# Value rows for the level table: one DRAM round trip cut into three

## The chip, the cores and the metric

The kernel runs on one core of one Trainium2 chip. The metric is the device time of one execution in microseconds. The engines are TensorE (PE; PEld is its weight load), VectorE (DVE), ScalarE (ACT), GpSimd (POOL) and SyncE (SP, here the engine that issues nearly all DMAs). Each engine works through its own program in order; semaphores tie the programs together.

## The reference

For 32 batches of 256 tokens and 128 features: a layer norm, an attention with decay and level weights, and a mixture of 8 experts (top 1), added to the input. The part that matters here:

```python
g = -softplus(x @ Wg.T + bg);  G = cumsum(g, axis=1)
lam = softplus((x @ Wdl.T).reshape(b, t, H, LV) + Lparam)
logdecay = G[t] - G[s]                      # per head, for s <= t
lamw = lam[t, level(t - s)]                 # level 0: s == t, level l: t - s in [2^(l-1), 2^l)
A = scores * exp(logdecay) * lamw
y = A @ v
```

`lamw` and `logdecay` both belong to the exponent if the logarithm of `lam` is taken: A = scores * exp(G[t] + ln lam[t, level(t-s)] - G[s]). The kernel computes the first two terms by a matrix product with a constant table.

## The kernel before

The work goes in bodies, one per batch b (0 to 31); the expert stage stands between batch 15 and batch 16 (about 328 to 480 us). In a body each engine does the attention of batch b and prepares batch b + 1. The order in each engine is written out by hand; there is no scheduler. In a body TensorE does, in order: the last weighted sum of the batch before (`weigh(b - 1, 2)`, L716), the table product of the first unit (`arguments(b, k, 0)`, L688), scores and `u` (L582 to L584), the table product of the two other units, and the products that prepare the next batch. Bodies 4 to 14 also send normalised rows to their expert slots: GpSimd issues six indirect DMAs each (L1480), and SyncE loads expert weights in bodies 4 to 11. These are called sending bodies in the text below, and those that do neither quiet ones.

The table product multiplies `level` (117 rows, constant zeros and ones) with `val`, 117 rows by 8 heads by 258 positions in 16-bit floats. Its first 108 rows (`VR`) are the logarithms of `lam` for 6 query offsets q, 2 parts p and 9 levels l: part 0 is the value rounded to 16 bits (the high values), part 1 the rest (the low values). The next 3 rows are the gates' sums in three parts, and the last 6 a constant mask. The values are computed with levels and heads along the partitions and must become rows of `val`, so they go through DRAM:

- ScalarE writes the high values into `p2` (`value_high`, L924; semaphore `vhigh_done`).
- VectorE subtracts to get the low values (`parts`, L1153; `part_step`).
- GpSimd makes the gates' three parts in `pg` (`gate_parts`, L1453 to L1461; `gpart_step`). This is ready well before the values.
- SyncE (`value_rows`) writes `p2` to DRAM (L491), then `pg` (L493), waits for both on one semaphore `vsent` (L497), and reads both back into `val` (L497, L499; `vrows`). A wait on `arg_full` keeps the reads behind the last product that uses the old `val`.
- TensorE waits for `vrows` at the first table product of the next body.

SyncE's body is `value_rows(b + 1)`, then expert weights or the zeroing of expert rows, then the store of the batch before, then the load of the rows for the next result. Before the first body it runs `value_rows(0)`, and right behind it loads more rows and columns of x (`tiles`, `columns`, L428 and L432). The router product of body 0 (L611) waits for `columns(2)`, semaphore `xT_in2`.

Of the kernel before, what the change touches and what calls it, by code (L numbers as in the profile page):

```python
# [28 lines left out]
F16 = mybir.dt.float16  # L29
# [4 lines left out]
H = 8  # L34
LV = 9
TW = 6
TA = -(-T // TW)
TP = TA * TW
NPL, NPG = 2, 3
# [46 lines left out]
def level_constants():  # L86


    d = np.arange(TW)[:, None] + (E0 - np.arange(LW)[None, :])
    lvl = np.where(d <= 0, 0, np.floor(np.log2(np.maximum(d, 1))).astype(int) + 1)  # L90
    m = np.zeros((KR, LW), np.float32)
    for q in range(TW):
        for p in range(NPL):
            for l in range(LV):
                m[(q * NPL + p) * LV + l] = (d[q] >= 0) & (lvl[q] == l)
    m[VR:GR] = np.array([G_SCALE, 1.0, 1.0])[:, None]
    m[GR:] = G_SCALE * (d < 0)
    causal = np.zeros((TW, H, TP), np.float32)
    for q in range(TW):
        causal[q, :, q::TW] = BIG  # L100
    return {
        "c_level": f16_bits(m), "c_causal": f16_bits(causal.reshape(TW, H * TP)),
        "c_before": bf16_bits(np.triu(np.ones((P, P), np.float32), 1)), "c_all": bf16_bits(np.ones((P, P), np.float32)),
        "c_eid": bf16_bits(np.tile(np.arange(E, dtype=np.float32), (P, 1))), "c_kP": np.tile(P * np.arange(NT, dtype=np.float32), (P, 1)),
        "c_tile": np.tile(np.arange(ST, dtype=np.float32), (P, 1)),
        "c_ident": np.eye(P, dtype=np.float32),
    }


def build(nc, a, out):  # L110
    ctx = ExitStack()
    with ctx:
# [6 lines left out]
        def sem(name):  # L119
            return ctx.enter_context(nc.semaphore(name))  # L120
# [249 lines left out]
        vhigh_done = sem("vhigh_done")  # L370
        part_step = sem("part_step")
        gpart_step = sem("gpart_step")
        vsent = sem("vsent")
        vrows = sem("vrows")
        arg_full = sem("arg_full")
        exp_done = sem("exp_done")
# [32 lines left out]
        x_dram = a["x"].rearrange("(n p) d -> p n d", p=P)  # L409
        out_dram = out.rearrange("(n p) d -> p n d", p=P)  # L410
        rows_dram = nc.dram_tensor("rows_by_slot", (ST * P, XW), F32, kind="Internal").ap()
        v_dram = nc.dram_tensor("values_by_level", (TW, NPL, VC, TP), F16, kind="Internal").ap()
        g_dram = nc.dram_tensor("gates_by_part", (NPG, H, T), F16, kind="Internal").ap()
        y_dram = nc.dram_tensor("y_by_slot", (ST * P, D), F32, kind="Internal").ap()
        rows_tiles = rows_dram.rearrange("(n p) d -> p n d", p=P)
# [3 lines left out]


        W_IN = 7 * 16
        VROWS = 32

        @block.sync
        def _(sp):
# [61 lines left out]

            def value_rows(c):

                sp.wait_ge(part_step, c + 1)  # L490
                sp.dma_start(v_dram.rearrange("q p v t -> v (q p) t"), p2[:].rearrange("v q p t -> v (q p) t")).then_inc(vsent, 16)  # L491
                sp.wait_ge(gpart_step, NGS * c + NGS)
                sp.dma_start(g_dram.rearrange("p h t -> h p t"), pg[GP:ZR]).then_inc(vsent, 16)  # L493
                if not (isinstance(c, int) and c == 0):
                    sp.wait_ge(arg_full, 3 * c)
                sp.wait_ge(vsent, 32 * c + 32)
                sp.dma_start(val[0:VR].rearrange("r h t -> r (h t)"),  # L497
                             v_dram.rearrange("q p (l h) t -> (q p l) (h t)", h=H)).then_inc(vrows, 16)
                sp.dma_start(val[VR:GR, :, 0:T], g_dram).then_inc(vrows, 16)  # L499

            sp.wait_ge(const_set, CONSTS)
# [338 lines left out]
        def _(act):  # L840
# [79 lines left out]
            def value_high(c):  # L920
                act.wait_ge(lnlam_done, c + 1)
                if not (isinstance(c, int) and c == 0):
                    act.wait_ge(vsent, 32 * c)
                nc.scalar.copy(owned(0), by_q).then_inc(vhigh_done, 1)  # L924

            def z_out(b, part):
# [128 lines left out]
        def _(dve):  # L1055
# [92 lines left out]
            def parts(c, first=False):  # L1148

                dve.wait_ge(vhigh_done, c + 1)  # L1150
                if not first:
                    dve.wait_ge(vsent, 32 * c)
                nc.vector.tensor_tensor(owned(1), by_q, owned(0), ALU.subtract).then_inc(part_step, 1)  # L1153

            def gates_out(b, k):
# [266 lines left out]
        def _(pool):  # L1422
# [23 lines left out]
            def gate_parts(c):  # L1446

                pool.wait_ge(scan_done, c + 1)
                if not (isinstance(c, int) and c == 0):
                    pool.wait_ge(vsent, 32 * c)  # L1450
                g, rest = gsum[GP:ZR, :], grest[GP:ZR, :]
                const = lambda n: consts[GP:ZR, n:n + 1].broadcast_to([H, T])
                nc.gpsimd.tensor_tensor(pg[GP:ZR, 0, :], g, const(4), ALU.mult).then_inc(gpart_step, 1)  # L1453
                pool.wait_ge(gpart_step, NGS * c + 1)
                nc.gpsimd.tensor_tensor(rest, pg[GP:ZR, 0, :], const(5), ALU.mult).then_inc(gpart_step, 1)
                pool.wait_ge(gpart_step, NGS * c + 2)
                nc.gpsimd.tensor_tensor(rest, g, rest, ALU.add).then_inc(gpart_step, 1)
                pool.wait_ge(gpart_step, NGS * c + 3)
                nc.gpsimd.tensor_tensor(pg[GP:ZR, 1, :], rest, const(6), ALU.add).then_inc(gpart_step, 1)
                pool.wait_ge(gpart_step, NGS * c + 4)  # L1460
                nc.gpsimd.tensor_tensor(pg[GP:ZR, 2, :], rest, pg[GP:ZR, 1, :], ALU.subtract).then_inc(gpart_step, 1)  # L1461
                pool.wait_ge(gpart_step, NGS * c + 5)
# [180 lines left out]
```

## Time and profile before

| | us |
|---|---|
| median of 3 runs | 781.32 (778.93 to 781.65) |
| profiled execution | 775.29 |
| its span | 773.3 |
| TensorE busy | 737.4 (95%) |
| VectorE busy | 559.4 (72%) |
| ScalarE busy | 548.5 (71%) |
| GpSimd busy | 498.3 (64%) |

The span runs from the first to the last instruction of the core. The rows further below come from this one profiled execution. Idle time of an engine counts only where it is the one that the end depends on; the chain of waits gives that order.

### The profile page before, as it was taken

Reading aid. Unit: us, or ns where it says so; the run is one execution under the profiler, and the core shown is the slowest. Engines: PE = TensorE matmul, PEld = TensorE weight load, DVE = VectorE, ACT = ScalarE, POOL = GpSimd, SP = SyncE. Lnnn points to the kernel's source line nnn. Section 1 sums busy time; section 2 is a strip of 40 time slices with the busy share of each in tenths; the row PEclk is TensorE's granted clock in tenths of the full one; section 3 lists DMA queues with packets and bytes.
Section 4 is the critical chain, followed back from the end, with each engine's and each line's share of the span. In section 5 each row is a group of like instructions: output and inputs, shape, how many; then the busy total and the mean of one; then the engine's idle time right before and its main releaser. Section 6 shows DMA issues by size and latency. Waiting matters only on the chain.

```text
span 773.3 us, 23837 instructions
## 1 busy us (share of the span) xinstructions
PE 737.4 (95%) x6939; PEld 670.7 (87%) x6940; DVE 559.4 (72%) x1315; ACT 548.5 (71%) x1643; POOL 498.3 (64%) x906
## 2 busy tenths in 40 slices
PE   5888999999999999999999999899999999999996
PEld 4677888888888899899999999799998999999995
DVE  5658998788888878855445553778778877787765
ACT  4677788888888887755555556577777777777664
POOL 1213448777777777447777775377777777777684
PEclk9999999999999999999999999999999999999999
DMA  6775446433333332232222221233333333333332
GB/s 243 250 201 138 111 113 178 123 113 109 116 109 109 110 90 85 79 104 71 68 67 68 66 69 41 56 90 101 91 88 92 92 94 103 98 88 101 99 111 60
DMA packets 104874, 81.11 MB, mean 105 GB/s; under 512 B 9480, under 2 KB 94973, under 8 KB 104323
## 3 DMA queue, kind: packets, MB, share of 16 engines
q1 hardware_dynamic: 100739, 72.11, 33.1%
q0 software_dynamic: 4096, 8.53, 3.7%
q8 instruction: 19, 0.31, 0.2%
q14 instruction: 20, 0.16, 0.1%
HBM read 45.74 MB, written 34.86 MB: 104 GB/s over the span
## 4 chain that ended last, share of the span: by engine, by line
PE 74%; DMA 9%; DVE 9%; ACT 3%; issue 3%; SPq 1%; DVEq 0%; ACTq 0%
PE acc L716 16%; PE arg L781 9%; PE misc L582 6%; PE arg L688 6%; PE misc L584 6%; PE misc L583 6%; DMA gates_by_part<-pg 5%; PE sc L582 5%; PE sc L584 4%; PE sc L583 4%; PE acc L791 4%; PE misc L791 4%; DMA val<-gates_by_part 4%; ACT expo L937 2%; DVE att L1168 1%
## 5 line engine op out<-in xcount | busy, mean ns | idle before, releaser
L937 ACT ACTIVATE expo<-arg,negG 128x128 f32<-128x128 f32 x768 | 208.4, 383 | 55.2 <-PE arg L688 53.2
L716 PE MATMUL acc<-u,att 128*128 128x128 f32 x1536 | 189.6, 277 | 0.1
L716 PEld LDWEIGHTS acc<-u,att 128*128 128x128 f32 x1536 | 179.3, 192 | 0.6 <-ACT logit L888 0.4
L1168 DVE TENSOR_TENSOR att<-sc,expo 128x512 f32<-128x512 f32 x192 | 123.3, 683 | 14.3 <-ACT expo L937 8.3
L1006 ACT ACTIVATE att<-arg,b1t 128x128 f32<-128x128 f32 x288 | 82.0, 368 | 61.3 <-PE arg L781 61.3
L847 ACT CAST z_p<-misc 128x512 fp32r<-128x512 f32 x128 | 75.0, 586 | 51.3 <-PE misc L584 43.6
L1121 DVE TENSOR_TENSOR z_p<-misc,z_p 128x512 fp32r<-128x512 f32 x128 | 85.2, 685 | 18.2 <-ACT z_p L847 17.9
L1444 POOL TENSOR_TENSOR idle<-idle 1x1 f32<-1x1 f32 x194 | 39.3, 203 | 90.9 <-ACT rstd L855 42.4
L582 PE MATMUL sc<-z_p,xT_p 128*128 128x512 f32 x192 | 82.3, 429 | 0.1
L688 PEld LDWEIGHTS arg<-val,level 117*128 117x128 f16 x2144 | 65.7, 97 | 17.1 <-issue 16.7
L781 PE MATMUL arg<-att,w1cur 128*128 128x128 f32 x576 | 77.3, 277 | 1.2
L582 PE MATMUL misc<-xT_p,m_p 128*128 128x256 f32 x256 | 76.9, 300 | 0.6 <-DVE z_p L1121 0.6
L584 PE MATMUL sc<-z_p,xT_p 128*128 128x512 f32 x192 | 76.6, 399 | 0.0
L583 PE MATMUL sc<-z_p,xT_p 128*128 128x512 f32 x192 | 76.2, 397 | 0.0
L688 PE MATMUL arg<-val,level 117*128 117x48 f16 (+2 forms) x2144 | 71.0, 186 | 4.9 <-DMA val<-gates_by_part 4.8
L1480 POOL DMA_INDIRECT rows_by_slot<-rowst,slotst x64 | 64.1, 1001 | 17.9 <-issue 17.6
L781 PEld LDWEIGHTS arg<-att,w1cur 128*128 128x128 f32 x576 | 69.9, 192 | 4.5 <-issue 4.5
L1492 POOL DMA_INDIRECT got<-y_by_slot,slotst x60 | 61.4, 1024 | 18.9 <-issue 18.9
L584 PE MATMUL misc<-xT_p,m_p 128*128 128x256 f32 x256 | 71.4, 279 | 0.0
L583 PE MATMUL misc<-xT_p,m_p 128*128 128x256 f32 x256 | 71.4, 279 | 0.0
L1453 POOL TENSOR_TENSOR pg<-gsum,consts 8x256 f16<-8x256 f32 x31 | 19.0, 611 | 64.3 <-DVE gsum L1146 59.6
L582 PE MATMUL misc<-n_p,xT_p 128*128 128x512 f32 x128 | 53.5, 418 | 3.8 <-ACT u L944 2.3
(169 smaller groups left out, 1663.7 us busy)
## 6 DMA issues: line engine op xcount, KB each, us to landing
values_by_level<-p SPq DMA_DIRECT2D x32, 435.4 KB
val<-values_by_level SPq DMA_DIRECT2D x32, 435.4 KB
rows_by_slot<-rowst SPq DMA_DIRECT2D x4, 1188.0 KB, 8.0
xs<-rows_by_slot SPq DMA_DIRECT2D x72, 66.0 KB, 1.8
y_by_slot<-got SPq DMA_DIRECT2D x72, 64.0 KB, 1.6
out<-base SPq DMA_DIRECT2D x32, 128.0 KB, 1.9
w<-in_xT SPq DMA_DIRECT2D x2, 1024.0 KB, 8.3
wstage<-in_w SPq DMA_DIRECT2D x1, 2048.0 KB, 9.6
```

Of the source, the lines that this page charges most:

```text
L582: nc.tensor.matmul(dst, lhs(0), rhs(0), start=True, stop=False)
L583: nc.tensor.matmul(dst, lhs(0), rhs(1), start=False, stop=False)
L584: return nc.tensor.matmul(dst, lhs(1), rhs(0), start=False, stop=True)
L688: mm = nc.tensor.matmul(arg[:, half, :, t - at:end - at], level[:, x:x + P], val[:, :, t:end], start=(t == at), stop=True, skip_group_chec ...
L716: mm = nc.tensor.matmul(acc[:, qt, :], att[:, n, h, :], u[:, ks, h * D:(h + 1) * D], start=(h == 0 and n < 2), stop=(h == H - 1 and n != 1))
L781: mm = nc.tensor.matmul(arg_bank[q % 2][:, t * P:(t + 1) * P], w1cur[:, q % 2, t * P:(t + 1) * P], xfT[:, q % 2, :], start=True, stop=True)
L847: nc.scalar.copy(dst, src).then_inc(high_done, 1)
L937: ins = nc.scalar.activation(expo[:, m, h, :].rearrange("p (a c) -> p a c", a=2), arg[:, :, h, :], ACT.Exp, bias=negG[:, k, ks, h:h + 1])
L1006: ins = nc.scalar.activation(hT[:, q % 2, t * P:(t + 1) * P], arg_bank[q % 2][:, t * P:(t + 1) * P], ACT.Silu, bias=b1t[:, bass.ds(e, 1), t])
L1121: nc.vector.tensor_tensor(dst, src, as_f32(hi), ALU.subtract).then_inc(misc_used, 1)
L1168: nc.vector.tensor_tensor(att[:, n, 4 * half:4 * half + 4, :], sc[:, half], expo[:, m, 4 * half:4 * half + 4, :], ALU.mult).then_inc(mult_ ...
L1480: nc.gpsimd.indirect_dma_start(out=rows_dram, out_offset=bass.IndirectOffsetOnAxis(ap=slotst[:, q:q + 1], axis=0), in_=rowst[:, q, :], in_ ...
```

## The change

The values' part index p becomes the outer index in DRAM and in the table's rows, so that the high values form one contiguous block (54 rows) and the low ones another. `value_rows` then makes three round trips, each with a semaphore of its own: high values written when ScalarE is done with them, low values when VectorE is, gates as before; each read waits only for its own write. The engines that overwrite `p2` or `pg` for the next batch wait for the one write that reads what they overwrite. The number of increments that TensorE waits for per body grows from 32 to 48, as there are three reads.

```diff
-                m[(q * NPL + p) * LV + l] = (d[q] >= 0) & (lvl[q] == l)
+                m[(p * TW + q) * LV + l] = (d[q] >= 0) & (lvl[q] == l)
...
-        vsent = sem("vsent")
+        vsent = [sem(f"vsent{p}") for p in range(NPL)]
+        gsent = sem("gsent")
...
-        v_dram = nc.dram_tensor("values_by_level", (TW, NPL, VC, TP), F16, kind="Internal").ap()
+        v_dram = nc.dram_tensor("values_by_level", (NPL, TW, VC, TP), F16, kind="Internal").ap()
...
-        VROWS = 32
+        VROWS = 48
...
             def value_rows(c):
 
+                def write(p):
+                    sp.dma_start(v_dram[p].rearrange("q v t -> v q t"), p2[:, :, p, :]).then_inc(vsent[p], 16)
+
+                def read(p):
+                    sp.wait_ge(vsent[p], 16 * c + 16)
+                    sp.dma_start(val[p * VR // NPL:(p + 1) * VR // NPL].rearrange("r h t -> r (h t)"),
+                                 v_dram[p].rearrange("q (l h) t -> (q l) (h t)", h=H)).then_inc(vrows, 16)
+
+                sp.wait_ge(vhigh_done, c + 1)
+                write(0)
                 sp.wait_ge(part_step, c + 1)
-                sp.dma_start(v_dram.rearrange("q p v t -> v (q p) t"), p2[:].rearrange("v q p t -> v (q p) t")).then_inc(vsent, 16)
+                write(1)
                 sp.wait_ge(gpart_step, NGS * c + NGS)
-                sp.dma_start(g_dram.rearrange("p h t -> h p t"), pg[GP:ZR]).then_inc(vsent, 16)
+                sp.dma_start(g_dram.rearrange("p h t -> h p t"), pg[GP:ZR]).then_inc(gsent, 16)
                 if not (isinstance(c, int) and c == 0):
                     sp.wait_ge(arg_full, 3 * c)
-                sp.wait_ge(vsent, 32 * c + 32)
-                sp.dma_start(val[0:VR].rearrange("r h t -> r (h t)"),
-                             v_dram.rearrange("q p (l h) t -> (q p l) (h t)", h=H)).then_inc(vrows, 16)
+                read(0)
+                read(1)
+                sp.wait_ge(gsent, 16 * c + 16)
                 sp.dma_start(val[VR:GR, :, 0:T], g_dram).then_inc(vrows, 16)
...
-                    act.wait_ge(vsent, 32 * c)
+                    act.wait_ge(vsent[0], 16 * c)
...
-                    dve.wait_ge(vsent, 32 * c)
+                    dve.wait_ge(vsent[1], 16 * c)
...
-                    pool.wait_ge(vsent, 32 * c)
+                    pool.wait_ge(gsent, 16 * c)
```

SyncE's order in a looped sending body before the change, from the values' write to the first expert weights (`p` stands for `p2`, ISA and REGISTER_ALU rows are waits and register work, in brackets the semaphores waited for):

```order
L491 DMA values_by_level<-p 72x12x258 [waits part_step]
L492 ISA
L493 DMA gates_by_part<-pg 8x3x256 [waits gpart_step]
L495 REGISTER_ALU
L496 ISA [waits arg_full]
L497 DMA val<-values_by_level 108x2064 [waits vsent]
L499 DMA val<-gates_by_part 3x8x256
L456 ISA
L456 DMA wstage<-in_w 128x512
```

The same place of the changed kernel:

```order
L492 DMA values_by_level<-p 72x6x258 [waits vhigh_done]
L492 DMA values_by_level<-p 72x6x258 [waits part_step]
L503 ISA
L504 DMA gates_by_part<-pg 8x3x256 [waits gpart_step]
L506 REGISTER_ALU
L495 ISA [waits arg_full]
L496 DMA val<-values_by_level 54x2064 [waits vsent0]
L496 DMA val<-values_by_level 54x2064 [waits vsent1]
L510 DMA val<-gates_by_part 3x8x256 [waits gsent]
L457 ISA
L457 DMA wstage<-in_w 128x512
```

A write of half the values now stands ahead of the wait for `part_step`, and the two reads of 54 rows wait for one write each, where one read of 108 rows waited for everything.

SyncE at the program's start before the change, the first table and the loads behind it:

```order
L491 DMA values_by_level<-p 72x12x258 [waits part_step,const_set]
L493 DMA gates_by_part<-pg 8x3x256 [waits gpart_step]
L497 DMA val<-values_by_level 108x2064 [waits vsent]
L499 DMA val<-gates_by_part 3x8x256
L428 DMA xn_all<-in_x 128x12x128 [waits mn_full]
L432 DMA wstage<-in_xT 128x2048 x2
```

The same place of the changed kernel:

```order
L492 DMA values_by_level<-p 72x6x258 [waits vhigh_done,const_set]
L492 DMA values_by_level<-p 72x6x258 [waits part_step]
L504 DMA gates_by_part<-pg 8x3x256 [waits gpart_step]
L496 DMA val<-values_by_level 54x2064 [waits vsent0]
L496 DMA val<-values_by_level 54x2064 [waits vsent1]
L510 DMA val<-gates_by_part 3x8x256 [waits gsent]
L429 DMA xn_all<-in_x 128x12x128 [waits mn_full]
L433 DMA wstage<-in_xT 128x2048 x2
```

The loads of x stand behind six DMAs instead of four, the last of which now waits for the gates' write alone.

## Rows read from the trace of the kernel before

**Rows 1.** The page, busy time (share of the span) and instructions of each engine:

```profile
PE 737.4 (95%) x6939; PEld 670.7 (87%) x6940; DVE 559.4 (72%) x1315; ACT 548.5 (71%) x1643; POOL 498.3 (64%) x906
```

**Rows 2.** Waits of TensorE, whole span: waiting line, awaited; us in total, times, longest

```profile
PE arg L688 <- DMA val<-gates_by_part: 4.8, 9, 1.0
```

**Rows 3.** Waits of TensorE from 110 to 260 us

```profile
PE arg L688 <- DMA val<-gates_by_part: 3.2, 7, 0.8
PE misc L582 <- DVE xT_p L1121: 0.8, 1, 0.8
```

**Rows 4.** Waits of TensorE from 0 to 60 us

```profile
PE arg L688 <- DMA val<-gates_by_part: 1.0, 1, 1.0
```

**Rows 5.** Chain of waits in a sending body: start us, us, what

```profile
218.19 0.34 SPq L491
218.68 4.66 DMA gates_by_part<-pg
...
223.71 3.54 DMA val<-gates_by_part
227.38 0.75 PE arg L688 x23
```

**Rows 6.** Chain of waits in a quiet body

```profile
570.76 3.57 PE acc L716 x32
574.33 0.58 PE arg L688 x23
```

**Rows 7.** SyncE's issues in that quiet body: start us, us, engine, line, operation

```profile
565.33 0.34 SPq L491 DMA_DIRECT2D values_by_level<-p  x1
565.81 0.39 SPq L493 DMA_DIRECT2D gates_by_part<-pg  x1
569.79 0.31 SPq L497 DMA_DIRECT2D val<-values_by_level  x1
570.14 0.75 SPq L499 DMA_DIRECT2D val<-gates_by_part  x1
```

**Rows 8.** Stretches there: us, busy (x) by engine; TensorE clock, DMA share, GB/s

```profile
566.10:569.20 3.10, 3.10 (x28) 3.01 (x27) 1.56 (x3) 2.20 (x6) 1.95 (x4) 1.00 0.65 169
569.20:570.60 1.40, 1.40 (x15) 1.40 (x13) 1.40 (x4) 0.51 (x1) 1.40 (x3) 1.00 0.00 0
570.60:573.30 2.70, 2.70 (x27) 2.70 (x26) 2.57 (x6) 1.58 (x4) 1.67 (x3) 1.00 0.64 194
```

**Rows 9.** SyncE's issue of the values' write in three other bodies

```profile
107.53 0.33 SPq L491 DMA_DIRECT2D values_by_level<-p  x1
...
273.19 0.33 SPq L491 DMA_DIRECT2D values_by_level<-p  x1
...
726.31 0.33 SPq L491 DMA_DIRECT2D values_by_level<-p  x1
```

**Rows 10.** ScalarE's high values, at the start and in the quiet body

```profile
16.25 1.07 ACT L924 CAST p<-lnlam 72x258 f16<-72x258 f32 x1
...
562.70 1.11 ACT L924 CAST p<-lnlam 72x258 f16<-72x258 f32 x1
```

**Rows 11.** Waits of SyncE, whole span

```profile
SPq L491 <- DVE p L1153: 211.7, 31, 12.5
```

**Rows 12.** A sending body as a stretch; order PE, PEld, DVE, ACT, POOL

```profile
236.40:255.20 18.80, 18.16 (x178) 16.33 (x177) 15.24 (x41) 15.69 (x48) 14.70 (x25) 1.00 0.38 112
```

**Rows 13.** SyncE's issues at the start

```profile
19.18 0.32 SPq L491 DMA_DIRECT2D values_by_level<-p  x1
...
25.36 1.90 SPq L432 DMA_DIRECT2D wstage<-in_xT  x2
```

**Rows 14.** TensorE at the start; in brackets idle time before and what ended it

```profile
27.61 0.81 PE L688 MATMUL arg<-val,level 117*128 117x48 f16 x23 [0.98 <-DMA val<-gates_by_part]
...
34.17 1.06 PE L611 MATMUL acc<-wstage,gate 128*32 128x512 f32 x8 [1.24 <-issue]
```

**Rows 15.** A stretch of the start, columns as in rows 8

```profile
28.10:31.40 3.30, 3.30 (x18) 2.63 (x14) 1.61 (x5) 2.91 (x10) 1.34 (x3) 0.50 1.10 355
```

**Rows 16.** The page, DMA issues: KB each, median us from issue to landing

```profile
gate<-in_gate SPq DMA_DIRECT2D x1, 4.0 KB, 2.1
```

## The prediction

> **What bounds the kernel now.** I read the busy shares first, then the waits of TensorE, then the chain of waits in three places, then SyncE's issues and short stretches around one round trip through DRAM. TensorE is busy for 737.4 of 773.3 us [rows 1], so a change on the DMA side can win only where TensorE stands and waits for a DMA. Over the whole span it does so at the table product (L688) for 4.8 us in 9 places [rows 2]: 3.2 us in seven of the bodies that also send rows to their expert slots [rows 3], 1.0 us at the first table [rows 4], and the rest, 4.8 - 3.2 - 1.0 = 0.6 us, once outside both. I count nothing for that one: it lies in the bodies next to the expert stage, outside the difference that I take below.
>
> I write W for the moment in which SyncE issues the write of the level values. In the body at W = 218.19 the chain goes: write of the values, write of the gates issued at 218.68 and landed 4.66 us later, reads (that of the gates at 223.71), TensorE at 227.38 [rows 5]. So the table is there at about W + 9.1. In a quiet body (W = 565.33) TensorE starts at 574.33, W + 9.0, behind its own matmuls and without a wait [rows 6]; that is the moment from which a late table costs. How the trip spends its time is seen there too: reads are issued at W + 4.46 and W + 4.81 [rows 7]; the DMA engines are busy from 566.1 to 569.2, idle until 570.6, and busy again through 573.3 [rows 8]. So packets start 0.8 us after an issue, both writes flow for 3.1 us, SyncE learns of it 0.6 us after the last packet, and the reads flow for some 2.7 us; with about 0.3 to 0.6 us until TensorE can see them (in the body at 218.19 the gates' read took 3.54 us from issue to landing [rows 5]) the table lands at W + 8.3 to 8.6. The quiet bodies have only half a microsecond to spare.
>
> **What the waits cost in all.** From W = 107.53 to W = 273.19 there are nine bodies: 165.66 us [rows 9]. Nine quiet bodies, 565.33 to 726.31, take 160.98 us [rows 7, 9]. The difference is 4.7 us; the 3.2 us of shown waits are less, because the modelled ends of the matmuls overlap the next group by about 0.15 us, which is lost too when the table is late.
>
> **The change part by part.** (1) The high values' write moves ahead of VectorE's subtraction. ScalarE ends them at 562.70 + 1.11 = 563.81, W - 1.5 [rows 10]. SyncE stands idle by then: in 31 bodies it waits for the low values for 211.7 us, 6.8 us each [rows 11], so the write goes out at W - 1.5. (2) Each write carries half. A half takes 1.5 us if the bytes set it: W - 0.7 to W + 0.8 for the high ones, W + 0.8 to W + 2.3 for the low ones; the gates (issued as now at W + 0.48 [rows 7]) follow at once. With the 0.6 us above SyncE knows of the three at W + 1.4, W + 2.9 and W + 3.0. (3) The reads: high values issued at W + 1.4, flowing W + 2.2 to W + 3.5; low ones issued at W + 2.9, flowing W + 3.7 to W + 5.0; gates' read issued at W + 3.3, 0.75 us in its issue [rows 7], flowing behind the low values to W + 5.3, landed at W + 5.9. That is 2.4 to 2.7 us sooner than now. (4) In a sending body the gates' write lands at 218.68 + 4.66 = W + 5.15, 0.7 us later than in the quiet one [rows 5, 7], as POOL's row sends use the same DMA engines. With 0.7 to 1.7 us more for both legs the table lands at W + 6.6 to 7.6, well before W + 9.0. So the whole 4.7 us go.
>
> (5) Two more issues per body, 0.34 us each [rows 7], lie in SyncE's idle time: cost nothing; were they in the way, they would delay expert weights or stores, which are issued 1.5 us earlier than now. The new waits of ScalarE, VectorE and POOL (for the write of the batch before) ask for less than the old ones, each was met a body earlier: nothing. The reordered rows of the level table change the order of a sum, not its size: nothing.
>
> (6) What is late next in the sending bodies: in such a body of 18.8 us VectorE is busy 15.24 and ScalarE 15.69 us, TensorE 18.16 [rows 12], so with the wait gone TensorE stays the bound at 17.9 us.
>
> (7) The start. High values are done at 16.25 + 1.07 = 17.32 [rows 10] against W = 19.18 [rows 13], so the first table is there near 25 and TensorE's 0.98 us go (27.61 to 26.6) [rows 14]. Behind the table's reads SyncE issues the next rows and columns of x: the columns at 25.36 [rows 13]. They come 1.5 us earlier, since the gates' read moves from W + 4.81 to W + 3.3. The router matmul at 34.17 has 1.24 us of idle time in front [rows 14]; its waits are for such columns and for values that are long there, and TensorE would come to it at 34.17 - 1.24 - 0.98 = 31.95, the columns at 34.17 - 1.5 = 32.7. So the start wins up to 1.5 us. Behind it stand ScalarE and VectorE with work that partly hangs on other loads, so the bounds are 0 and 1.5; I take 1.2, nearer to the row of the wait. TensorE's clock is at its lower level, 0.50 (1.2 GHz), from 28.1 to 31.4 us [rows 15], just after the idle time at 27.61; it may stay up without that, but the router matmul waits for its columns either way, so I give nothing for it.
>
> Sum: 4.7 + 1.2 = 5.9 us. The profiled execution took 775.29 us (span 773.3), so it would take 769.4; the median of the runs shown is 781.32, 6.0 above it, and the same 5.9 us off gives **775.4 us**.
>
> One rule speaks against the split. The reads' flow of 2.7 us is for 108 rows [rows 8], and I halved it for 54. The Trainium skill (DMA: Bandwidth & Descriptors, "Why a DMA increments its semaphore by 16 and not by 1") says that a DMA runs on the largest number of engines up to 16 that divides the outer dimension of both sides. By it 108 rows ran on 12 engines with 9 rows each, and 54 rows run on 9 engines with 6 each, 12 for both halves: an estimate of 3.6 us of flow in place of 2.7, a table at W + 6.8 instead of W + 5.9, and in the worst sending body 8.5. The sum stays, but with less room, which is why the second case below has the chance that it has. No view of this trace shows the engines of one transfer.
>
> **The rivals.** *Half the gain.* If a half read takes as long as a whole one (2.7 us), they flow W + 2.2 to 4.9 and 4.9 to 7.6, and the table lands at W + 8.5: in time in quiet bodies, but at W + 9.2 and more in sending ones, about as now. Then only the start and the easier sending bodies win, some 2.3 us: 779.0. For it: the small gates' write needs over 4 us. Against: it stands behind the values there, and a 4 KB load lands in 2.1 us [rows 16]. Chance 0.2.
>
> *More than forecast.* The runs are 6.0 us slower than the profiled one. If a part of this is quiet bodies whose table is late (they have half a microsecond to spare), the change takes it too: 4 us more, 771.4. For it: the thin margin; against: nothing in the trace says where the 6.0 us are. Chance 0.13.
>
> *Another engine takes over.* ScalarE's or VectorE's order of work, not their busy time, holds the sending bodies at 18.4 us: only the start's 1.0 remains, 780.3. Against: no wait of TensorE for them in these bodies but one of 0.8 us [rows 3]. Chance 0.07.
>
> *Slower.* The place is the wait in front of L688 in the 18 quiet bodies, the mechanism that writes as well as reads keep their whole length when halved, or wait for one another. At full size: writes W - 0.7 to 2.3 and to 5.3, low values known at W + 6.2, their read until W + 9.7, table at W + 10.3, 1.3 us late in each body. It decides from W + 9.0 on. At W + 9.3 it costs 18 x 0.3 = 5.4 us there and about 8 x 0.5 = 4 in the sending bodies: 790.7. For it: the fixed 2.1 us of even a small load [rows 16], now five times per table besides the gates' read; against: SyncE's new waits are each for one transfer only, and every transfer is issued no later than now. Chance 0.07. The Trainium skill (same page, "Anatomy of one DMA") gives about 2.0 us fixed per DMA and its advice is to make transfers large; the row agrees on the size, and by the rule six trips in a row would be 12 us. They overlap, so I leave the chance low.
>
> **Numbers.** Forecast 0.53, the others as above. Changes within 0.5% (3.9 us) can hardly be told from none. Faster by more (below 777.4): 0.53 less a tenth, plus 0.13, plus a part of the half gain: 0.65. Same: 0.28. Slower: 0.07. The range 770.5 to 780.5 holds the forecast with the start at 0 or 1.5, the larger gain and the half gain, and leaves out the slower case.
>
> **What would show it.** Right: the first values' write 1.5 us ahead of the low values, its read before the gates' write has landed; no wait of L688 for a DMA; nine bodies in 161 us from the fifth on; first L688 near 26.6 and the router matmul near 32.7. Wrong: the gates' read issued later than W + 4; a landing later than W + 8; sending bodies of over 18 us with waits for ScalarE or VectorE in place of the DMA; quiet bodies over 17.9 us.

## The result, and the profile after

| | before | changed |
|---|---|---|
| median, us | 779.28 (776.18 to 781.65, 7 runs) | 772.77 (770.07 to 774.85, 7 runs) |
| profiled execution, us | 775.29 | 770.07 |
| its span, us | 773.3 | 768.2 |

The ratio is 0.9903, with a 95% interval of 0.9881 to 0.9925: faster by 1.0%. Forecast were 775.4 us and 5.9 us of gain; measured are 6.5 us between the medians. The second and third timing of the same kernel, on other chips, gave 0.9894 and 0.9908.

The page of the changed kernel: busy time of the engines, then the shares of the chain of waits by engine.

```profile
PE 735.6 (96%) x6940; PEld 671.0 (87%) x6940; DVE 559.6 (73%) x1315; ACT 547.3 (71%) x1643; POOL 498.3 (65%) x906
...
PE 84%; DVE 8%; DMA 3%; issue 2%; ACT 2%; SPq 0%; DVEq 0%; ACTq 0%
```

TensorE does the same work in 5 us less [rows 1]. What it waits for, over the whole span and then from 110 to 260 us (waiting line, awaited; us in total, times, longest):

```profile
PE arg L699 <- DMA val<-gates_by_part: 0.8, 2, 0.6
```

```profile
PE arg L699 <- DMA val<-gates_by_part: 0.3, 1, 0.3
```

The 4.8 us of waits for the table [rows 2] are 0.8 us, the 3.2 us in the sending bodies [rows 3] are 0.3 us. So the waits went, nearly all. How they went is another matter. SyncE's issues of one quiet body of the changed kernel, to be laid beside [rows 7] (start us, us, line, operation; low values ready at 560.18, which is W here):

```profile
558.71 0.35 SPq L492 DMA_DIRECT2D values_by_level<-p  x1
...
560.21 0.33 SPq L492 DMA_DIRECT2D values_by_level<-p  x1
560.68 0.29 SPq L504 DMA_DIRECT2D gates_by_part<-pg  x1
...
562.23 0.28 SPq L496 DMA_DIRECT2D val<-values_by_level  x1
...
564.00 0.28 SPq L496 DMA_DIRECT2D val<-values_by_level  x1
564.32 0.76 SPq L510 DMA_DIRECT2D val<-gates_by_part  x1
```

The first write goes out 1.5 us ahead of the second, as expected. But the first read is issued at W + 2.0 (expected W + 1.4), the second at W + 3.8 (expected W + 2.9) and the gates' read at W + 4.1 (expected W + 3.3; before W + 4.8). The same body in stretches, columns as in [rows 8]:

```profile
559.40:561.00 1.60, 1.60 (x12) 1.38 (x11) 0.78 (x1) 1.60 (x8) 1.30 (x2) 1.00 0.69 165
561.00:562.90 1.90, 1.90 (x17) 1.81 (x16) 0.42 (x1) 1.22 (x4) 1.74 (x3) 1.00 0.70 171
562.90:563.10 0.20, 0.20 (x4) 0.20 (x3) 0.16 (x1) 0.08 (x2) 0.15 (x1) 1.00 0.00 0
563.10:565.10 2.00, 2.00 (x20) 2.00 (x19) 1.99 (x4) 1.01 (x3) 0.70 (x2) 1.00 0.48 124
565.10:567.10 2.00, 2.00 (x20) 2.00 (x19) 1.97 (x4) 1.85 (x4) 2.00 (x3) 1.00 0.34 105
```

The writes end near 562.9, and SyncE knows of the second only at 564.00, 1.1 us later; the old pair needed 0.6 us in the body of [rows 7, 8]. The reads begin at 563.1 and take 4.0 us with a DMA share of 0.48 and 0.34, where 2.7 us with 0.64 stood before [rows 8]. In part that is so because the second read is issued only at 564.00; that the half reads also keep fewer DMA engines busy than a whole one is what e4 and e7 below bear out.

For each run below I took from the trace the last completion record of the table's reads, which no view prints, as the landing. It is given from the end of the low values (W, within 0.03 us), as a mean over the tables of ten quiet bodies (560 to 735 us) and of the eight sending bodies between 120 and 265 us. "Nine bodies" is the time from the low values of the fourth body's table to those of the thirteenth, as in the prediction. Low clock: the number of stretches of 3.4 us at 0.50 before the table of body 4 is used, and at the seam (batch 16).

| run | what it is | ratio to before (95%) | nine bodies, us | landing, quiet | landing, sending (latest) | low clock, start / seam |
|---|---|---|---|---|---|---|
| before | one write, one read | 1 | 165.7 | 8.4 | 9.3 (9.7) | 2 / 1 |
| e11 | before again | | 165.8 | 8.6 | 9.3 (9.6) | 2 / 1 |
| e12 | before, third | | 166.6 | 8.6 | 9.4 (10.2) | 4 / 1 |
| after | changed | 0.9903 (0.9881 to 0.9925) | 161.6 | 7.6 | 8.7 (9.2) | 1 / 2 |
| e5 | changed again | 0.9894 (0.9865 to 0.9923) | 162.4 | 7.5 | 8.9 (9.5) | 1 / 0 |
| e9 | changed, third | 0.9908 (0.9883 to 0.9932) | 162.0 | 7.5 | 8.8 (9.0) | 3 / 1 |
| e1 | early write, joint wait | 0.9975 (0.9955 to 0.9995) | 166.9 | 7.8 | 9.5 (10.4) | 1 / 1 |
| e2 | late writes, separate waits | 1.0037 (1.0014 to 1.0060) | 168.7 | 8.5 | 9.7 (10.2) | 3 / 0 |
| e4 | late writes, joint wait | 1.0240 (1.0201 to 1.0279) | 178.2 | 8.9 | 10.4 (11.2) | 0 / 1 |
| e3 | old start | 0.9936 (0.9914 to 0.9958) | 161.4 | 7.3 | 8.6 (9.2) | 2 / 2 |
| e10 | old start again | 0.9918 (0.9893 to 0.9944) | 162.0 | 7.4 | 8.8 (9.3) | 2 / 2 |
| e6 | one read of 108 rows | 0.9882 (0.9847 to 0.9918) | 162.9 | 7.5 | 8.9 (9.5) | 3 / 1 |
| e7 | reads of 48 and 60 rows | 0.9892 (0.9865 to 0.9919) | 160.9 | 6.9 | 7.6 (7.8) | 1 / 1 |
| e8 | e7, gates first | 0.9854 (0.9830 to 0.9879) | 160.9 | 6.8 | 7.6 (8.0) | 1 / 0 |

Ratios of e1 to e4 were taken on one chip, of e5 to e8 on a second, of e9 and e10 on a third; e11 and e12 were profiled only. Nine bodies without any wait take 9 x 17.89 = 161.0 us [rows 7, 9].

### The profile page after: what moved, and what is told of

Same layout as the page of the kernel before. It is cut to its first block, busy times and chain, and to the rows that moved or that the text cites. A ratio compares the mean times of both kernels' runs of the same rounds, so it can differ in the third digit from the quotient of the medians.

```text
span 768.2 us, 23902 instructions
## 1 busy us (share of the span) xinstructions
PE 735.6 (96%) x6940; PEld 671.0 (87%) x6940; DVE 559.6 (73%) x1315; ACT 547.3 (71%) x1643; POOL 498.3 (65%) x906
## 4 chain that ended last, share of the span: by engine, by line
PE 84%; DVE 8%; DMA 3%; issue 2%; ACT 2%; SPq 0%; DVEq 0%; ACTq 0%
PE acc L727 20%; PE arg L792 9%; PE misc L593 8%; PE misc L595 7%; PE misc L594 7%; PE arg L699 6%; PE sc L593 5%; PE sc L595 5%; PE sc L594 5%; PE acc L802 4%; PE misc L802 4%; DVE att L1179 1%; DMA val<-gates_by_part 1%; PE sc L784 1%; DMA values_by_level<-p 1%
## 5 line engine op out<-in xcount | busy, mean ns | idle before, releaser
L1179 DVE TENSOR_TENSOR att<-sc,expo 128x512 f32<-128x512 f32 x192 | 123.3, 683 | 15.5 <-ACT expo L948 8.3
L1132 DVE TENSOR_TENSOR z_p<-misc,z_p 128x512 fp32r<-128x512 f32 x128 | 85.2, 684 | 17.9 <-ACT z_p L858 17.5
L1491 POOL DMA_INDIRECT rows_by_slot<-rowst,slotst x64 | 63.3, 989 | 17.9 <-issue 17.6
```

Source lines behind the costliest of these rows:

```text
L1132: nc.vector.tensor_tensor(dst, src, as_f32(hi), ALU.subtract).then_inc(misc_used, 1)
L1179: nc.vector.tensor_tensor(att[:, n, 4 * half:4 * half + 4, :], sc[:, half], expo[:, m, 4 * half:4 * half + 4, :], ALU.mult).then_inc(mult_ ...
L1491: nc.gpsimd.indirect_dma_start(out=rows_dram, out_offset=bass.IndirectOffsetOnAxis(ap=slotst[:, q:q + 1], axis=0), in_=rowst[:, q, :], in_ ...
```

## The experiments

**e1, e2 and e4: which part does it.** Three kernels with the split into halves, but with the early write, the separate waits, or both taken back.

e1 keeps the early write and waits for all three writes at once:

```diff
+                sp.wait_ge(gsent, 16 * c + 16)
+                sp.wait_ge(vsent[1], 16 * c + 16)
                 read(0)
                 read(1)
-                sp.wait_ge(gsent, 16 * c + 16)
```

Expected: 

> The changed kernel, but both value reads and the gates' read wait for all three writes together; the early write of the high values stays. Theory A (landing is set by the last write's completion plus reads that are hardly shorter for being halved: the changed kernel's first read is issued at W + 2.0, its second at W + 3.8): the reads now start at W + 3.9 and, two halves long, the table lands near W + 8.4 in quiet bodies (no wait) and past W + 9.0 in sending ones. Nine bodies from the fourth W on take 163.5 to 165 us (before 165.7, after 161.6), total 2 to 3 us above the changed kernel. Theory B (the early write does it all, the separate waits nothing): nine bodies 161.6 us, total as the changed kernel, within 0.7 us.

Nine bodies took 166.9 us, even above the predicted 163.5 to 165, and the ratio is 0.9975: most of the gain is gone. The wait view of TensorE, whole span:

```profile
PE arg L700 <- DMA val<-gates_by_part: 6.2, 8, 1.8
```

It waits for the table in 8 places, 1.8 us at worst (that one at the start). Landing in quiet bodies, 7.8, hardly differs from the changed kernel's 7.5 to 7.6, against theory A's 8.4: there the reads started together flow almost as fast. In sending bodies it is 0.7 us later. So the separate waits are worth 4.5 to 5.3 us in nine sending bodies (166.9 against 161.6 and 162.4) and nothing in quiet ones; theory B is wrong. The total lost more than the 2 to 3 us of theory A: on the same chip e3 (below), which has all the waits apart and even the old start, took 770.52 us against e1's 774.45.

SyncE's reads in one quiet body of e1 (W = 563.81) show why the quiet bodies lose nothing:

```profile
567.26 0.64 SPq L496 DMA_DIRECT2D val<-values_by_level  x2
567.96 0.75 SPq L511 DMA_DIRECT2D val<-gates_by_part  x1
```

The first read goes out at W + 3.5, after all three writes are known, yet the second at W + 3.8, no later than in the changed kernel. There SyncE learns of the same second write at W + 3.9 (mean of ten quiet bodies), with the first read already under way; in e1 it does so at W + 3.3. Part of what the early read wins is lost again in this way.

e2 issues both writes at W and keeps the separate waits:

```diff
-                sp.wait_ge(vhigh_done, c + 1)
-                write(0)
                 sp.wait_ge(part_step, c + 1)
+                write(0)
                 write(1)
```

Expected: 

> The changed kernel, but both value writes are issued when the low values are there (W), one behind the other; separate waits and reads stay. Theory A: writes flow until W + 4 as before the change, the second is known near W + 4.9, its read lands near W + 8.5 to 8.8; in sending bodies the table is late as before: nine bodies 165 to 166.5 us, total within 1.5 us of the kernel before. Theory B' (the separate waits do it, not the early write): nine bodies 161.6 to 162.5, total as the changed kernel.

Landing 8.5 and 9.7, nine bodies 168.7 us, slower than before by 0.4%. TensorE's waits:

```profile
PE arg L698 <- DMA val<-gates_by_part: 7.5, 10, 1.3
```

Theory A had the landing right; the nine bodies came out over its 165 to 166.5, and the total over its 1.5 us. With the late write, separate waits do not even make up for what the split costs.

e4 takes both back in every body but keeps the new start:

```diff
+                start = isinstance(c, int) and c == 0
-                sp.wait_ge(vhigh_done, c + 1)
+                sp.wait_ge(vhigh_done if start else part_step, c + 1)
                 write(0)
-                sp.wait_ge(part_step, c + 1)
+                if start:
+                    sp.wait_ge(part_step, c + 1)
                 write(1)
...
+                if not start:
+                    sp.wait_ge(gsent, 16 * c + 16)
+                    sp.wait_ge(vsent[1], 16 * c + 16)
                 read(0)
                 read(1)
```

Expected: 

> The reverse: the first table as in the changed kernel; in all other bodies both writes after the low values, and one joint wait in front of two reads of 54 rows. Theory A (two reads of 54 rows take longer than one of 108, by some 0.7 us, as the page's rule on engines has it): the table lands near W + 9.2 in quiet bodies, so that 18 of them wait 0.2 to 0.5 us, and the sending ones near W + 10: nine bodies 168 to 171 us against 165.7 before, total 3 to 8 us above the kernel before less the start's 2 us. Theory D (reads cost by their bytes alone): nine bodies 165 to 166.5, quiet bodies 17.89 us, total 1 to 2 us below the kernel before.

This is the plain price of two writes and two reads in the order of before: landing 8.9 in quiet and 10.4 in sending bodies, 0.3 to 0.5 and 1.0 to 1.1 us later than before, and 2.4% slower. TensorE's waits over the whole span, then the longest of them with the idle time before it, and the stretch behind that one:

```profile
PE arg L704 <- DMA val<-gates_by_part: 16.6, 18, 2.3
```

```profile
133.94 0.75 PE L704 MATMUL arg<-val,level 117*128 117x48 f16 x23 [2.34 <-DMA val<-gates_by_part]
```

```profile
135.10:138.50 3.40, 3.40 (x10) 2.63 (x9) 0.69 (x1) 2.65 (x11) 2.80 (x6) 0.50 0.20 58
```

A late table was here also followed by a stretch at 0.50 of TensorE's clock, which the nine bodies of no other run have (twice, at 135.1 and 234.1 us, behind idle times of 2.34 and 2.00 us). Nine bodies took 178.2 us: more than theory A's 168 to 171, and far from D's 165; the total rose by some 19 us (2.4% of 775.5), where theory A had at most 8. The loss is in the reads. In quiet bodies SyncE knows of the writes at W + 4.3, sooner than before (W + 4.6 to 4.8 in the three profiles), but from the first to the last packet of the values' reads pass 2.7 us (the second is issued 0.3 us behind the first), where one whole read takes 2.3. Theory D, by which reads cost their bytes alone, falls.

**e3 and e10: what the start gives.** The first table in the old order, all else as changed:

```diff
+                start = isinstance(c, int) and c == 0
-                sp.wait_ge(vhigh_done, c + 1)
+                sp.wait_ge(part_step if start else vhigh_done, c + 1)
                 write(0)
-                sp.wait_ge(part_step, c + 1)
+                if not start:
+                    sp.wait_ge(part_step, c + 1)
                 write(1)
...
+                if start:
+                    sp.wait_ge(gsent, 16)
+                    sp.wait_ge(vsent[1], 16)
                 read(0)
                 read(1)
```

Expected of e3: 

> The changed kernel in every body, but the first table (ahead of body 0) is made in the old order: both writes after the low values, one joint wait. Theory A (the start gives 1.2 us by the loads of x issued earlier, and its other 1.1 us come from a stretch of low TensorE clock that falls away): first L699 near 27.6 to 28.2 (two reads of 54 rows), the router matmul near 34.2, TensorE of body 4 1.2 to 2.3 us later than in the changed kernel; nine bodies 161.6 as there. Total 1.2 to 2.3 us above the changed kernel. Theory C (the start's gain is caught up later by bounds of VectorE's sorting): total as the changed kernel.

Expected of e10: 

> The kernel of e3 (the first table in the old order, all else as changed), now beside the changed kernel on one chip. Theory S (the start's earlier loads of x are worth 1.2 us and nothing catches it up): 0.8 to 2.0 us above e9 in the medians, and about 1.2 us at equal mean clock. Theory C (the start's gain is lost again in the sorting bodies and only the bodies' 4 us count): within 0.6 us of e9.

Expected of e9, its partner: 

> The changed kernel unaltered once more, as the partner of e10 on the same chip. All theories: 0.988 to 0.993 of the kernel before.

e3 came out at 0.9936, on a chip where the changed kernel was not timed; its first table product is at 28.55 us, later than theory A's 28.2, and its router matmul at 33.78, a little before the 34.2. On the third chip e10's median is 772.93 us and e9's 772.01: 0.9 us, 0.0010 in the ratio, which lies inside either interval. So the start is worth something like 1 us, consistent with theory S, but C is not excluded by the timing. TensorE at the start of the changed kernel, beside [rows 14]:

```profile
26.80 0.74 PE L699 MATMUL arg<-val,level 117*128 117x48 f16 x23 [0.58 <-DMA val<-gates_by_part]
...
32.96 1.07 PE L622 MATMUL acc<-wstage,gate 128*32 128x512 f32 x8 [2.35 <-issue]
```

and of e10:

```profile
29.05 0.74 PE L704 MATMUL arg<-val,level 117*128 117x48 f16 x23 [2.88 <-DMA val<-gates_by_part]
...
34.67 1.06 PE L627 MATMUL acc<-wstage,gate 128*32 128x512 f32 x8 [0.25 <-issue]
```

The router matmul starts at 32.96 instead of 34.17 us, 1.2 us sooner, and at 34.67 with the old start. Single executions scatter by more than that: it is at 34.17, 35.76 and 35.54 in the three profiles of the kernel before (mean 35.2) and at 32.96, 32.41 and 33.62 in those of the changed one (mean 33.0). In all six it starts 0.09 us after the last completion record of its columns (before 34.08, changed 32.87), so the wait that the prediction named is the one that decides here.

**e5 to e8: can the reads be made shorter.** e5 is the changed kernel again. e6 reads all 108 value rows at once:

```diff
-        VROWS = 48
+        VROWS = 32
...
-                read(0)
-                read(1)
+                sp.wait_ge(vsent[0], 16 * c + 16)
+                sp.wait_ge(vsent[1], 16 * c + 16)
+                sp.dma_start(val[0:VR].rearrange("r h t -> r (h t)"),
+                             v_dram.rearrange("p q (l h) t -> (p q l) (h t)", h=H)).then_inc(vrows, 16)
```

Expected of e5: 

> The changed kernel unaltered, timed beside the kernel before on this chip and beside the three variants below. Theory A: ratio to the kernel before 0.988 to 0.993, nine sending bodies 161.0 to 162.0 us, as in the first pair of profiles; the clock at the seam (batch 16) may differ.

Expected of e6: 

> The changed kernel with both early and separate writes, but one read of all 108 value rows, which waits for both; the gates' read waits for its own write. Theory A (a read of 54 rows takes nearly as long as one of 108, so the second half's read is what ends last and the first half's read ahead of it gains little): the table lands at W + 7.5 to 7.9 in quiet bodies and W + 8.5 to 9.0 in sending ones, nine bodies 161.2 to 162.3 us, total as the changed kernel within 0.3%. Theory B (the early read of the high rows is what wins): landing a half read later, W + 8.6 and W + 9.5, nine bodies 165 us, total 3 to 4 us above the changed kernel.

e6 lands at 7.5 and 8.9, just as e5 (7.5 and 8.9); ratios 0.9882 and 0.9894, no difference. An early read of 54 rows with a second one behind it is worth no more than one whole read that waits for both writes: what the early start wins, the split of the read costs. Beside e1, where the two half reads also wait for both writes, e6 lands 0.6 us sooner in sending bodies (8.9 against 9.5); e1 waits for the gates' write too, but that is known only 0.2 us behind the values'. Theory B is wrong.

e7 cuts the reads at row 48 instead of 54:

```diff
-                read(0)
-                read(1)
+                rows = v_dram.rearrange("p q (l h) t -> (p q l) (h t)", h=H)
+                for p, (lo, hi) in enumerate(((0, 48), (48, VR))):
+                    sp.wait_ge(vsent[p], 16 * c + 16)
+                    sp.dma_start(val[lo:hi].rearrange("r h t -> r (h t)"), rows[lo:hi]).then_inc(vrows, 16)
```

Expected: 

> The changed kernel, but the reads take rows 0 to 47 (after the high values' write) and 48 to 107 (after the low values' write) instead of 54 and 54. By the page's rule these run on 16 and 15 engines with 3 and 4 rows each, where the changed kernel's ran on 9 with 6 each. Theory A (the rule holds and the rows per engine set a read's length, 0.22 us each): the second read flows 0.5 us shorter, the table lands at W + 6.9 to 7.3 in quiet bodies and below W + 8.6 in sending ones; no wait of L699 at all: nine bodies 161.0 us, total 0.5 to 1 us below the changed kernel. Theory R (a read's length has nothing to do with how its rows divide): landing within 0.2 us of the changed kernel's.

The table lands at 6.9 in quiet and 7.6 in sending bodies, 0.6 and 1.3 us sooner than e5; the latest of the sending ones at 7.8. No line of TensorE's waits names the table any more, and nine bodies take 160.9 us. SyncE's reads in one sending body of the changed kernel (W = 123.13):

```profile
125.13 0.28 SPq L496 DMA_DIRECT2D val<-values_by_level  x1
...
127.64 0.26 SPq L496 DMA_DIRECT2D val<-values_by_level  x1
127.95 0.75 SPq L510 DMA_DIRECT2D val<-gates_by_part  x1
```

and of e7 (W = 124.36):

```profile
126.86 0.32 SPq L510 DMA_DIRECT2D val<-values_by_level  x1
...
128.84 0.32 SPq L510 DMA_DIRECT2D val<-values_by_level  x1
129.20 0.75 SPq L512 DMA_DIRECT2D val<-gates_by_part  x1
```

The last reads are issued at the same distance from W, 4.5 and 4.8 us, in both. They land at W + 8.6 in the first and W + 7.6 in the second: the difference is in the reads themselves. The Trainium skill's rule (DMA: Bandwidth & Descriptors, "Why a DMA increments its semaphore by 16 and not by 1") gives 9 engines for 54 rows and 16 and 15 for 48 and 60. The completion records agree: per table there are 17 for the reads of before, 24 for those of the changed kernel and 36 in e7, which are 12 + 1 + 3 + 1, 9 + 1 + 9 + 1 + 3 + 1 and 16 + 15 + 1 + 3 + 1 if each engine that is used leaves one and the engines that are not used leave one together (the 3 + 1 are the gates' read).

The median is 769.46 us against e5's 769.75: no gain that can be told, because nothing waited much any more.

e8 moves the gates to the front as well; SyncE's order is: write of the high values, write of the gates, write of the low values, read of the gates, reads of 48 and 60 rows.

```diff
                 sp.wait_ge(vhigh_done, c + 1)
                 write(0)
+                sp.wait_ge(gpart_step, NGS * c + NGS)
+                sp.dma_start(g_dram.rearrange("p h t -> h p t"), pg[GP:ZR]).then_inc(gsent, 16)
                 sp.wait_ge(part_step, c + 1)
                 write(1)
-                sp.wait_ge(gpart_step, NGS * c + NGS)
-                sp.dma_start(g_dram.rearrange("p h t -> h p t"), pg[GP:ZR]).then_inc(gsent, 16)
...
-                read(0)
-                read(1)
                 sp.wait_ge(gsent, 16 * c + 16)
                 sp.dma_start(val[VR:GR, :, 0:T], g_dram).then_inc(vrows, 16)
+                rows = v_dram.rearrange("p q (l h) t -> (p q l) (h t)", h=H)
+                for p, (lo, hi) in enumerate(((0, 48), (48, VR))):
+                    sp.wait_ge(vsent[p], 16 * c + 16)
+                    sp.dma_start(val[lo:hi].rearrange("r h t -> r (h t)"), rows[lo:hi]).then_inc(vrows, 16)
```

Expected: 

> As e7, and the gates' write goes between the two values' writes, their read ahead of the values' reads. Theory A (the gates' read, issued last and 0.75 us in its issue, ends the table's landing): landing another 0.3 to 0.5 us sooner, W + 6.5 to 7.0 in quiet bodies; since nothing waits for the table any more in bodies, only the start wins (first L699 0.3 to 0.5 us sooner, loads of x 0.4 us sooner). Total 0 to 1 us below e7. Rival: the gates' write between the values' writes delays the low values by as much: landing as e7.

It has the lowest ratio of all, though the intervals overlap: 767.52 us (766.53 to 768.23), ratio 0.9854, 2.2 us below e5 and 1.9 below e7 on the same chip, where at most 1 was expected. The table lands no sooner than in e7 (6.8 and 7.6), so theory A's 0.3 to 0.5 us did not come and the rival had the landing right; the first table product is later than in e7 (27.31 against 26.51 us). Of the 2.2 us between the spans of the two profiles (767.4 and 765.2) 1.5 us are at the seam, where e7 has a stretch of low clock and e8 has none, and 0.7 us before body 4. The mean granted clock over the timed runs was 0.995, against e5's 0.994 and e7's 0.991, so the lead over e7 may be clock altogether. Why the clock was better I have not shown.

**e11 and e12: the kernel before again.** Unaltered. With the old start, e10 was still 6.3 us faster than before (772.93 against 779.23), more than the 4.1 us of nine bodies.

Expected of e11: 

> The kernel before, unaltered, profiled again, since timed it gains more (6.3 us even with the old start, e10) than the nine bodies of the two first profiles show (4.1 us). Theory T (other executions of the kernel before have more and longer waits of L688 for the table than the one read at first, also in quiet bodies, whose table lands 0.2 to 0.6 us before it is needed): L688 waits for the DMA over 6 us in total in more than 9 places, nine sending bodies above 166.5 us, quiet ones above 161.0. Theory U (the first profile was typical, and the rest is the clock and the start): L688 waits 4 to 5.5 us, nine bodies 165 to 166.3 us, and the difference lies in stretches of low clock.

Expected of e12: 

> As e11, a third profile of the kernel before, for the spread between executions; the two theories as there.

TensorE's waits for the table, e11 and then e12:

```profile
PE arg L688 <- DMA val<-gates_by_part: 7.0, 10, 2.3
```

```profile
PE arg L688 <- DMA val<-gates_by_part: 6.4, 10, 1.3
```

Both executions wait longer than the one read at first (4.8 us in 9 places [rows 2]), as theory T says. In the nine sending bodies e12 is with T (166.6 us, where T had above 166.5) and e11 with U (165.8, where U had up to 166.3). Nine quiet ones take 161.05 and 161.15 us: above T's 161.0 by the letter, but within 0.2 us of the first profile's 160.98, so little is to be had there. Of e11's additional 2.2 us of waits 1.3 are at the start, 0.6 in the sending bodies and 0.3 in one body near the end; in e12 1.5 us are in the sending bodies, one more of which waits, and 0.3 in the body before the expert stage. The profile of the prediction was the kindest of three: 775.29 us against 778.83 and 779.73.

## Why the prediction was right, and where it was not

The result, 772.77 us, lies in the range, and its direction and size were right: 5.9 us were forecast, 6.5 measured. That the size came so near is in part luck, as the sending bodies gave less than their term of the sum and the start more. Three profiles of either kernel (775.29, 778.83, 779.73 and 770.07, 769.89, 772.35 us) show where the 7.2 us between their means are, by the start of TensorE's first table product in a body:

| stretch | before, mean of 3 | changed, mean of 3 | gain |
|---|---|---|---|
| start to body 4 | 118.0 | 115.7 | 2.3 |
| body 4 to body 16 | 364.3 | 359.8 | 4.5 |
| seam (16 to 17) | 22.7 | 22.6 | 0.1 |
| body 17 to 31 | 250.2 | 250.0 | 0.2 |

*The 4.7 us of the sending bodies* came as 4.1 us in the first pair and 4.0 us in the mean of three. Right, up to a rest: the table is still late now and then (0.3 us in the view above). Step (6), that TensorE stays the bound, was right as well: 17.9 us a body, with ScalarE at 15.5 and VectorE at 15.05 us busy in the body from 212.9 to 230.8 us:

```profile
212.90:230.80 17.90, 17.90 (x177) 16.31 (x177) 15.05 (x38) 15.50 (x48) 14.06 (x24) 1.00 0.40 115
```

*Steps (2) and (3), the landing, were wrong by 1.7 us.* I had W + 5.9 for a quiet body; it was W + 7.6, 0.8 us sooner than before instead of 2.4 to 2.7. Three terms were too small (all as means of ten quiet bodies of the changed kernel). The low values' write flowed from W + 0.9 to W + 2.8 with the gates behind it, 1.9 us and not 1.5. SyncE knew of it 1.05 us after its last packet and not 0.6; I had read that 0.6 off one body, and the same ten bodies of the kernel before have 0.84 in the mean. So the gates' read went out at W + 4.2 and not W + 3.3. From there to the landing passed 3.4 us and not 2.6, because I took half the rows for half the time; e7, cut at row 48, has 2.7 us there. By the rule that I wrote beside the sum and did not put into it the reads would have landed at W + 6.8; the rule was the better guide, and e7 shows that it holds. The gain survived because it needed only a landing before W + 9.0, which is luck as far as the terms go. Two of the signs that the prediction named for being wrong did appear: a gates' read issued later than W + 4, and landings later than W + 8, the latter in the sending bodies. In sending bodies the margin that I gave as 1.4 us or more was 0.3 us on average, and below nothing at worst. That is the mechanism of the case "half the gain", true in kind and smaller in size: the landing that it put at W + 8.5 in a quiet body came at 7.6.

*The slower case.* For this kernel it did not come true: in quiet bodies the table landed at W + 7.6 and not at W + 10.3 (W + 10.0, if the low values are known 0.6 us after their last packet as elsewhere in the prediction). But halves do take more than half the time, and e4 shows what that costs where nothing is issued earlier: the same number of transfers, the same bytes, 2.4% slower. The waits are at the line that the case had named, but only 2.2 us of them in the quiet bodies where it had put them; 13.5 us are in the bodies before the expert stage. So the split by itself is a loss, which the early write and the separate waits outweigh. The fixed time per DMA that the prediction cites is given there for DMAs that GpSimd issues (Trainium skill, DMA: Bandwidth & Descriptors, "Anatomy of one DMA"), while the table's are SyncE's; no run here times one of them alone.

*The waits that I counted at nothing.* The wait of 0.6 us near 319 us did go: tables 13 to 15 take 36.57 us before and 35.77 after. It came back at once, as the stretch from there to body 16 takes 161.23 us before and 161.99 after. Counting it at nothing was right.

*The start.* I forecast 1.2 us and had 0 to 1.5 as bounds. The profiles show 2.3 us, e10 against e9 0.9 us. The mechanism was right, its size was not: 2.2 of the 2.3 us are there at the router matmul already (35.2 against 33.0 us). SyncE issues its columns 1.4 us sooner in the mean of three (24.2 against 25.6), near my 1.5, but they land 2.2 us sooner. From the issue to the landing pass 8.3 to 10.0 us in these six profiles; what makes the difference is open, and with three executions of each kernel so is how much of it is chance. Single executions differ besides by the clock: in the fourteen profiles of the table the table product of body 4 starts between 113.5 and 119.6 us, nearly in the order of the stretches at 0.50 clock before it: none, 113.5; one, 113.7 to 115.7; two, 116.2 to 118.3; three or four, 117.3 to 119.6. The kernel before had 2, 2 and 4 of them, the changed one 1, 1 and 3. Whether the change makes them fewer or these six executions fell so is open. The eight profiles that write the first table's high values early have 0 to 3 of them, 11 together, the six that do not 2 to 4, 15 together, which is a hint and no proof.

*The case "more than forecast"* had two parts. That other executions wait more than the first profile is true (e11, e12), but the quiet bodies, where I had looked for it, hold next to nothing: nine of them take at most 0.2 us more than in the first profile.

## What to carry to other kernels

When a transfer is split to overlap its halves, first work out how many DMA engines each half gets from its row count: two reads of 54 rows landed 0.6 to 1.3 us later than reads of 48 and 60, and the split alone, without anything issued earlier, made the kernel 2.4% slower. What won was issuing the first write as soon as its data were there (e2, without it, is no faster than before). The separate waits only make good what the split of the read costs: with the read split and one joint wait most of the gain is lost (e1), while one whole read behind both values' writes keeps all of it (e6). A single read would have done here. Profile the kernel before more than once if the expected gain is under 1%: the one execution read here showed 4.8 us of waits, two others 7.0 and 6.4.

## What the runs showed of the hardware

*A read's length goes by its rows per engine.* 48 + 60 rows land 0.6 us (quiet) and 1.3 us (beside GpSimd's row sends) sooner than 54 + 54, with the last issue at the same time. One read of 108 rows is no slower than two of 54.

*TensorE's clock at the seam decides 2.7 us.* In the body that follows the expert stage TensorE waits 2.3 us for ScalarE in every profile. What follows differs between executions of one kernel. The changed kernel's first profile and then the second (e5), the same stretch:

```profile
481.10:487.80 6.70, 6.05 (x36) 4.87 (x37) 4.26 (x8) 4.87 (x16) 2.48 (x4) 0.50 0.14 34
```

```profile
481.00:487.80 6.80, 4.46 (x43) 3.41 (x43) 5.97 (x14) 4.71 (x15) 4.73 (x7) 1.00 0.01 4
```

The granted clock is 0.50 (1.2 GHz) in the one and 1.00 (2.4 GHz) in the other. From table product to table product the seam took 21.2 us where there was no low stretch (e2, e5, e8), 22.5 to 22.8 us with one of 3.4 us (eight profiles), and 23.6 to 23.9 us with two of them (after, e3, e10). A difference of 1 to 3 us between two single executions of this kernel can be that alone.

*When a write is known.* From the last packet of the values' writes until SyncE knows of it pass, as means over ten quiet bodies, 0.84, 1.02 and 1.02 us in the kernel before (three profiles), 1.05, 1.04 and 1.00 in the changed one, 0.61 in e1, 0.70 in e6, 0.83 in e2 and 0.59 in e4. The writes of the changed kernel, e1 and e6 are the same, so their size is not what decides; in the changed kernel a read is under way by then, in e1 and e6 none is. But the kernel before has no read under way either, so this is not all of it, and the cause stays open. A term of 0.6 us read off a single body is too little to build on.
